# Order of the work at the end of a sparsemax attention, the layer norm behind it and the router of the next stage

## The edit

The second half of stage b, the norm of stage c and the router products are put in another order on PE, ACT and DVE.

- PE: the loop of turn, values, output product for groups 4 to 7 is written out. Two turns come first, then 3 unread matmuls (each two records of L276), then the rest; the turn of the first half of the normed rows stands between output products 5 and 6, and output product 7 waits for DVE's copy of that half, since both use bank 3. Router products of groups 0 to 3, 4 and 5, and 6 and 7 stand apart, with the turn of pair 2 before all of them and that of pair 3 before the last. They go to bank 7 and no longer to 4. The 8 unread matmuls of before at this place are gone.
- ACT: the clips of groups 4 to 7 stand between the copies, and no longer ahead of them. The roots and copies of the norm stand between the copies of the attention.
- DVE: groups 0 to 3 are added, and the variance and scaling of that half follow at once. Then groups 4 and 5 are added, get their variance, and are scaled as a pair; then groups 6 and 7.
- The marks `ln_var` and `ln_std` count three steps in this norm and no longer two.

```diff
@@ -152,8 +152,8 @@
         tick = sb("tick", [P, 1])
         links = [0]
 
-        WARM_TURN, WARM_SORTED, WARM_ADDED, WARM_LN, WARM_START = 6, 14, 10, 8, 14
-        LN_BANKS = ((0, 1, 2, 3), (4, 5, 6, 7), (4, 5, 6, 7), (0, 1, 2, 3), (6, 7, 4, 5), (4, 5, 6, 7))
+        WARM_TURN, WARM_SORTED, WARM_TURNED, WARM_ADDED, WARM_LN, WARM_START = 6, 14, 3, 10, 8, 14
+        LN_BANKS = ((0, 1, 2, 3), (4, 5, 6, 7), (7, 3, 4, 5), (0, 1, 2, 3), (6, 7, 4, 5), (4, 5, 6, 7))
 
         def link(eng, ins):
 
@@ -174,6 +174,10 @@
 
         def dve_stats(dve, g):
             return dve.bn_stats(stats[:, g, :], x[:, g, :])
+
+        def ln_mark(k, half):
+
+            return 2 * k + half + 1 + (k > 2)
 
         def dve_variances(dve, half):
 
@@ -186,11 +190,34 @@
         def dve_scale(dve, k, half):
 
             gs = slice(4 * half, 4 * half + 4)
-            dve.wait_ge(ln_std, 2 * k + half + 1)
+            dve.wait_ge(ln_std, ln_mark(k, half))
             link(dve, dve.reciprocal(rstd[:, gs], std[:, gs]))
             for g in range(4 * half, 4 * half + 4):
                 dve.tensor_scalar(z[:, g, :], x[:, g, :], mv[:, g, 0:1], rstd[:, g:g + 1],
                                   ALU.subtract, ALU.mult).then_inc(ln_z, 1)
+
+        def dve_variances_pair(dve, j):
+
+            for g in (2 * j, 2 * j + 1):
+                i = dve.bn_aggr(mv[:, g, :], stats[:, g, :])
+            link(dve, i)
+            gs = slice(2 * j, 2 * j + 2)
+            dve.tensor_scalar(veps[:, gs], mv[:, gs, 1], EPS, None, ALU.add).then_inc(ln_var, 1)
+
+        def dve_scale_pair(dve, j):
+
+            dve.wait_ge(ln_std, 4 + j)
+            gs = slice(2 * j, 2 * j + 2)
+            link(dve, dve.reciprocal(rstd[:, gs], std[:, gs]))
+            for g in (2 * j, 2 * j + 1):
+                dve.tensor_scalar(z[:, g, :], x[:, g, :], mv[:, g, 0:1], rstd[:, g:g + 1],
+                                  ALU.subtract, ALU.mult).then_inc(ln_z, 1)
+
+        def act_std_pair(act, j):
+
+            act.wait_ge(ln_var, 4 + j)
+            gs = slice(2 * j, 2 * j + 2)
+            act.activation(std[:, gs], veps[:, gs], ACT.Sqrt).then_inc(ln_std, 1)
 
         def zT_out(k, j):
 
@@ -239,7 +266,7 @@
 
         def act_std(act, k, half):
 
-            act.wait_ge(ln_var, 2 * k + half + 1)
+            act.wait_ge(ln_var, ln_mark(k, half))
             gs = slice(4 * half, 4 * half + 4)
             act.activation(std[:, gs], veps[:, gs], ACT.Sqrt).then_inc(ln_std, 1)
 
@@ -254,9 +281,9 @@
                 if (k, half) not in ((1, 1), (3, 1)):
                     act_zT(act, k, half)
 
-        def pe_turn_z(pe, k, half):
-
-            for j in (2 * half, 2 * half + 1):
+        def pe_turn_z(pe, k, half, js=(0, 1)):
+
+            for j in (2 * half + i for i in js):
                 pe.wait_ge(ln_z, G * k + 2 * j + 2)
                 for g in (2 * j, 2 * j + 1):
                     for dt in range(DT):
@@ -675,7 +702,40 @@
             attend(0, 4)
             pe.wait_ge(q["sorted"], 64)
             pe_keep_warm(pe, WARM_SORTED, 7)
-            attend(4, G)
+            turn(4)
+            turn(5)
+            pe_keep_warm(pe, WARM_TURNED, 7)
+            values(4)
+            turn(6)
+            values(5)
+            project(4)
+            turn(7)
+            values(6)
+            project(5)
+            pe_turn_z(pe, 2, 0)
+            values(7)
+            project(6)
+            pe.wait_ge(ln_zT_dve, 5)
+            project(7)
+
+        def pe_router_c(pe):
+
+            def logits(gs):
+                for g in gs:
+                    for k in range(DT):
+                        i = pe.matmul(bank[7][:, g * E0:g * E0 + E0], zT[:, k, g * P:g * P + P], c_gate[:, k, :],
+                                      start=(k == 0), stop=(k == DT - 1))
+                return i
+
+            wait_weights(pe, 2)
+            pe_turn_z(pe, 2, 1, (0,))
+            pe_wait_zT(pe, 2, 0)
+            logits(range(4))
+            pe.wait_ge(ln_zT_act, 6)
+            logits((4, 5))
+            pe_turn_z(pe, 2, 1, (1,))
+            pe.wait_ge(ln_zT_dve, 6)
+            logits((6, 7)).then_inc(r_logit, 1)
 
         V_BANK = (4, 5, 7, 6, 6, 7, 4, 5)
 
@@ -870,6 +930,11 @@
             for g in range(4):
                 logits_out(g)
 
+            def clip(g):
+
+                act.wait_ge(q["lowered"], g + 1)
+                act.activation(S[:, g, :], S[:, g, :], ACT.Relu).then_inc(q["probs"], 1)
+
             def prepare(t):
 
                 if t == 0:
@@ -926,10 +991,26 @@
                                     logits_out(g)
                         steps += 1
                     src, dst = dst, (sort_b if dst is sort_a else sort_a)
-                for g in range(4 * half, 4 * half + 4):
-                    act.wait_ge(q["lowered"], g + 1)
-                    act.activation(S[:, g, :], S[:, g, :], ACT.Relu).then_inc(q["probs"], 1)
-            act_attend(act, 1, 4, G)
+                if half == 0:
+                    for g in range(4):
+                        clip(g)
+            clip(4)
+            clip(5)
+            act_turned(act, 1, 4)
+            clip(6)
+            act_turned(act, 1, 5)
+            clip(7)
+            act_values_out(act, 1, 4)
+            act_turned(act, 1, 6)
+            act_std(act, 2, 0)
+            act_values_out(act, 1, 5)
+            act_turned(act, 1, 7)
+            act_values_out(act, 1, 6)
+            act_zT(act, 2, 0)
+            act_values_out(act, 1, 7)
+            act_std_pair(act, 2)
+            act_zT(act, 2, 1)
+            act_std_pair(act, 3)
 
         def act_keys_queries_e(act, c, n, o):
 
@@ -1133,8 +1214,30 @@
                     tau_g = stat.rearrange("p (w r v h) -> p w r v h", r=2, v=2, h=H // 2)[:, g // 2, :, g % 2, :]
                     dve.tensor_tensor(s_g, s_g, tau_g[:, :, :, None].broadcast_to([P, 2, H // 2, L]),
                                       ALU.subtract).then_inc(q["lowered"], 1)
-            for g in range(G):
-                dve_residual(dve, 1, g)
+
+            def added(g):
+
+                dve.wait_ge(q["out"], g + 1)
+                dve.tensor_tensor(x[:, g, :], bank[g % 4][:, 0:D], x[:, g, :], ALU.add).then_inc(q["added"], 1)
+                dve.wait_ge(q["added"], g + 1)
+                return dve_stats(dve, g)
+
+            for g in range(4):
+                i = added(g)
+            link(dve, i)
+            dve_variances(dve, 0)
+            dve_scale(dve, 2, 0)
+            for j in (2, 3):
+                for g in (2 * j, 2 * j + 1):
+                    i = added(g)
+                link(dve, i)
+                if j == 3:
+                    dve.memset(tick[:, :], 0.0).then_inc(x_done, 1)
+                dve_variances_pair(dve, j)
+                if j == 2:
+                    dve_zT(dve, 2, 0)
+                dve_scale_pair(dve, j)
+            dve_zT(dve, 2, 1)
 
         ROPE_SWAP = [i ^ 1 for i in range(32)]
 
@@ -1318,15 +1421,7 @@
                 sp.dma_start(x[:, gs, :], acc_dram.rearrange("(g p) d -> p g d", p=P)[:, gs, :]).then_inc(loaded_x[half], 16)
 
         def pe_stage_c(pe):
-            wait_weights(pe, 2)
-            pe_turn_z(pe, 2, 1)
-            pe_wait_zT(pe, 2, 0)
-            pe_wait_zT(pe, 2, 1)
-            for g in range(G):
-                for k in range(DT):
-                    i = pe.matmul(bank[4][:, g * E0:g * E0 + E0], zT[:, k, g * P:g * P + P], c_gate[:, k, :],
-                                  start=(k == 0), stop=(k == DT - 1))
-            i.then_inc(r_logit, 1)
+            pe_router_c(pe)
 
             def shared(c):
 
@@ -1512,7 +1607,7 @@
 
             link(dve, dve.memset(c_sc[0:32, :], 0.0))
             dve.wait_ge(r_logit, 1)
-            logits = bank[4][:, 0:P].rearrange("p (g e) -> p g e", g=G)
+            logits = bank[7][:, 0:P].rearrange("p (g e) -> p g e", g=G)
             m_b, r_b = (t[:, :, None].broadcast_to([P, G, E0]) for t in (c_m, c_r))
             link(dve, dve.tensor_reduce(c_m, logits, AX_X, ALU.max))
             dve.tensor_tensor(c_p, logits, m_b, ALU.subtract).then_inc(r_sub, 1)
@@ -2294,9 +2389,9 @@
                 if k == 2:
                     pe.wait_ge(c_added, 16 * E0)
                     pe_keep_warm(pe, WARM_ADDED, 1)
-                if k in (0, 1, 2, 4):
+                if k in (0, 2, 4):
                     pe_turn_z(pe, k + 1, 0)
-                    if k in (1, 4):
+                    if k == 4:
                         pe_keep_warm(pe, WARM_LN, LN_BANKS[k + 1][3])
                 if k == last and k < 5:
                     pe_turn_z(pe, k + 1, 1)
@@ -2311,7 +2406,7 @@
             act.activation(brow[0:1, :], brow_raw, ACT.Copy).then_inc(bias_set, 1)
             for k in stages:
                 (act_stage_a, act_stage_b, act_stage_c, act_stage_d, act_stage_e, act_stage_f)[k](act)
-                if k in (0, 1, 2):
+                if k in (0, 2):
                     act_layernorm(act, k + 1)
 
         @block.vector
```

## What the kernel has to compute

```python
x = x + _L0_xattn_ref(_layernorm(x), ctx_1024, ...)          # stage a
x = x + _L0_attn_ref(_layernorm(x), w_attn, b_attn, ...)     # stage b: 16 heads, causal, sparsemax, output product
x = x + _L0_ffn_ref(_layernorm(x), gate_w, Wg, Wu, Wd, ...)  # stage c: 16 experts and a shared one
...                                                          # stages d, e, f
# in stage b
att = jnp.einsum('bhqd,bhkd->bhqk', q, k) * (1.0 / math.sqrt(hd))
att = sparsemax_lastdim(jnp.where(causal[None, None], att, -jnp.inf))   # maximum(z - tau, 0)
y = jnp.einsum('bhqk,bhkd->bhqd', att, v)
y.transpose(0, 2, 1, 3).reshape(B, T, C) @ w_proj + b_proj
# in stage c
scores = jax.nn.softmax(flat_x @ gate_w.T, axis=-1).T
topk_weight, topk_idx = jax.lax.top_k(scores, C)                # C = 128 of 1024 rows for each of 16 experts
```

## The kernel as it stood

| | |
|---|---|
| median of 3 runs | 882.21 us (878.65 to 882.87) |
| the profiled execution, its own time | 882.66 us |
| its span | 880.7 us, mean granted TensorE clock 0.957 |
| busy: PE, DVE, ACT, POOL | 90%, 66%, 44%, 33% of the span |
| chain that ended last, by engine | PE 73%, DVE 18%, ACT 4%, issue 3% |

### One profiled run, no edit

One profiled execution on the slowest core, in us unless ns is written; L12 is line 12 of the kernel. 1 busy time (PEld: TensorE's weight loads), 2 busy tenths in 40 slices (PEclk: granted clock), 3 DMA queues, 4 the chain that ended last, 5 costly groups with the idle time before them and its releaser, 6 DMA issues.

```text
span 880.7 us, 13873 instructions
## 1 busy us (share of the span) xinstructions
PE 794.9 (90%) x5418; PEld 642.8 (73%) x5418; DVE 583.6 (66%) x1104; ACT 384.5 (44%) x718; POOL 288.8 (33%) x245
## 2 busy tenths in 40 slices
PE   6988628888899999996899999997998999999998
PEld 4555317744688888885798988875675698998988
DVE  6554999569687888764465556547775484939381
ACT  3323523324267777751565546552444531304040
POOL 4000880013721211112565646571334232323200
PEclk9999957889999999998999999998999999999999
DMA  9940000094468999927143333200003210101001
GB/s 341 420 179 34 1 0 1 2 395 178 125 259 317 343 343 342 315 54 257 41 172 135 121 119 111 107 1 1 28 3 116 76 47 29 32 38 49 1 1 48
DMA packets 23586, 114.09 MB, mean 130 GB/s; under 512 B 2497, under 2 KB 9953, under 8 KB 11745
## 3 DMA queue, kind: packets, MB, share of 16 engines
q1 hardware_dynamic: 20450, 109.02, 32.8%
q0 software_dynamic: 3072, 4.20, 2.4%
HBM read 107.97 MB, written 5.24 MB: 129 GB/s over the span
## 4 chain that ended last, share of the span: by engine, by line
PE 73%; DVE 18%; ACT 4%; issue 3%; DMA 1%; POOL 0%; DVEq 0%; ACTq 0%; POOLq 0%
PE psum L135 37%; PE psum L1708 6%; PE psum L1410 3%; DVE arena L1114 2%; PE psum L1744 2%; DVE f_hT_hi L2224 2%; PE psum L1754 2%; PE psum L2091 2%; PE psum L686 2%; PE psum L1395 1%; PE psum L1720 1%; DVE arena L1537 1%; DVE arena L1113 1%; DVE arena L1538 1%; PE psum L1683 1%
## 5 line engine op out<-in xcount | busy, mean ns | idle before, releaser
L1510 DVE TENSOR_TENSOR we_lo<-arena,we_hi 128x1024 fp32r<-128x1024 f32 x80 | 96.0, 1218 | 21.7 <-ACT we_hi L1461 21.7
L2185 ACT ACTIVATE arena<-psum,bcol 128x512 f32<-128x512 f32 x64 | 44.0, 689 | 114.4 <-PE psum L135 88.3
L1461 ACT ACTIVATE we_hi<-arena 128x1024 fp32r<-128x1024 f32 x80 | 80.8, 1056 | 0.0
L135 PE MATMUL psum<-f_w_lo,f_hT_hi 128*128 128x256 f32 x256 | 72.4, 283 | 0.0
L135 PE MATMUL psum<-f_w_hi,f_hT_hi 128*128 128x256 f32 x256 | 72.4, 283 | 0.0
L135 PE MATMUL psum<-f_w_hi,f_hT_lo 128*128 128x256 f32 x256 | 72.3, 283 | 0.0
L1635 POOL DMA_INDIRECT acc_rows<-w_even,arena x16 | 26.6, 1662 | 126.1 <-DMA acc_rows<-w_even,arena 97.2
L1708 PE MATMUL psum<-arena 128*128 128x257 f32 x256 | 62.5, 387 | 1.0 <-DVE arena L1927 0.9
L2076 POOL CAST f_w_hi<-arena 128x2048 fp32r<-128x2048 f32 x8 | 16.0, 1996 | 138.1 <-PE psum L135 59.8
L2226 DVE TENSOR_TENSOR f_hT_lo<-arena,f_hT_hi 128x512 fp32r<-128x512 f32 x64 | 57.2, 894 | 2.2
L135 PE MATMUL psum<-we_hi,c_xgT_hi 128*128 128x512 f32 x128 | 53.8, 420 | 3.4 <-DVE c_xgT_lo L1564 3.4
(11 more groups left out here) (295 smaller groups left out, 2161.3 us busy)
## 6 DMA issues: line engine op xcount, KB each, us to landing
arena<-in_ctxT SPq DMA_DIRECT2D x16, 1028.0 KB, 9.0
arena<-in_ctx SPq DMA_DIRECT2D x16, 1024.0 KB
arena<-in_we_g SPq DMA_DIRECT2D x16, 1024.0 KB, 7.8
arena<-in_we_u SPq DMA_DIRECT2D x16, 1024.0 KB, 10.4
arena<-in_we_d SPq DMA_DIRECT2D x16, 1024.0 KB, 4.9
arena<-in_f_w SPq DMA_DIRECT2D x8, 1024.0 KB, 4.9
arena<-in_ctx_last SPq DMA_DIRECT2D x8, 512.0 KB
w_odd<-in_w SPq DMA_DIRECT2D x1, 2048.0 KB, 21.4
```

Source lines behind the costliest of these rows:

```text
L135: r = pe.matmul(o, lhsT[i][at_l], rhs[j][at_r], start=(start and n == 0), stop=(stop and n == 2))
L1461: act.activation(we_part(we_hi[e % 2], i), we_part(we[e % 3], i), ACT.Copy).then_inc(c_whi, 1)
L1510: dve.tensor_tensor(we_part(we_lo[e % 3], i), we_part(we[e % 3], i), we_part(we_hi[e % 2], i).bitcast(F32), ALU.subtract).then_inc(c_wlo, 1)
L2185: act.activation(f_tmp[c % 2], bank[c % 4][:, :], ACT.Gelu, bias=bcol[:, K_BE1 + e * 8 + m:K_BE1 + e * 8 + m + 1]).then_inc(f_gel, 1)
```

## Measured

The kernel needs nearly the same time, 0.45% less.

| | before | changed |
|---|---|---|
| median (lowest to highest), us | 879.69 (877.36 to 883.84), 16 runs | 875.66 (871.67 to 878.96), 16 runs |
| ratio, 95% interval | | 0.9955, 0.9936 to 0.9973 |
| span of the profiled execution, us | 880.7 | 876.1 |

The changed kernel is 4.0 us faster; by the interval of the ratio 2.4 to 5.6 us. Where the change acts, 6.3 us are won.

A forecast was written before the change was run, and what follows sets the result against it. One chain through attention, norm, router products, softmax, top-128 and experts was taken to set the end. Router split 2.8, last turn 0.45 and z 3.6 us sum to 6.8, less 0.6 for waits: 6.2, so 876.0 us, range 872.5 to 880.0.

The forecast's parts named there:

- the larger chance: For the whole kernel: 0.70 on faster by over 0.5%, against 0.24 within 0.5% and 0.06 slower by over 0.5%.
- the attention's tail: Last groups of the attention: the last output product should end some 1.2 us sooner, from clock and idle less added work.
- all behind it should shift by as much: After the last router product: everything later moves by the full gain, expert weights being loaded long before they are read.
- Splitting the router products: Behind the last copy of zT: only groups 6 and 7 remain, about 0.95 of 3.73 us, so 2.8 us go.
- The last turn: On PE before the last router products: the turn is half as long, 0.45 of 0.89 us.
- The 8 unread matmuls ahead of the last turn: On PE before the last turn: their 3.46 us were no cost of their own, as z came after them.
- The last rows of `z`: Norm output, ready at 175.59 us before: about 3.6 us sooner, some 2.4 from DVE and 1.2 from the output product.
- What DVE does behind the last output product: Norm on DVE: only a pair to aggregate and scale, no zT copy in between, some 2.4 us less.
- the three unread matmuls: New on PE in the attention's tail: counted as 1.3 us of added work against the gain there.
- The 0.6 us taken off for waits in the new order: Deducted from the sum, mainly for ACT's root for groups 4 and 5 standing behind the last values copy.
- Clock kept by the three unread matmuls in the tail: A follow-up's theory: without them the clock is 0.50 after 158 us, up to 2.5 us more, stretch 27 to 28.
- The way to a slower kernel: Gaps on PE keep the clock at 0.50 through the tail, costing about 9 us: 885 us; slower by over 0.5%, 0.06.

## Review

### Why the prediction was right in the stretch and too large for the whole

**The forecast: 6.2 us off, 876.0 us. Measured: 875.66 us, but 4.0 us off.** The forecast counted from 882.21 us, the median of three runs; over 16 runs the kernel before takes 879.69. The time fits in part because of that. The ratio, 0.9955, is a gain of just under 0.5%, and the larger chance had gone to more than that.

**The main cause of the gain: work taken from behind the last output product and the last copy.** From the thresholds of the sparsemax to the top-128 the change saves 6.27 us (33.20 to 26.93), and 6.5 in a second profile. With the router products put back together behind the last copy, 2.3 us of it were gone. With the second half of the norm put back into one step of four groups, and the router products of these groups together behind it, 2.6 us were gone, of which some 1.5 us were a lower granted clock and some 1.1 us the work itself. With the attention's tail alone in the new order, 2.2 us were won in the same stretch; there the granted clock, 0.50 from 160 to 165 us in the kernel before, was 1.00. These overlap and are not to be added.

**The step that failed: "all behind it should shift by as much".** It does as far as the experts, 5.7 us at the top-128 and 6.1 us at their end. Behind them, where `x` is read back from memory and normed for the next stage, 2.8 us are lost: 0.9 in that reload, 1.7 in the second query product behind it, 0.3 elsewhere. The change makes TensorE's program 5 matmuls shorter (8 unread ones gone, 3 new), and a packet of the instruction queue that came 7.1 us ahead of the reload of `x` now comes 0.9 us into it. The reload takes 4.68 us instead of 3.81, and the second query product runs partly at half clock, 5.42 us instead of 3.73. With 8 small unread matmuls added at an idle place, and nothing else, the packet was 7.1 us ahead again, the reload 3.80 us, the query product 3.73 us, and the kernel ran at 0.9923 of the kernel before, 6.8 us (0.9888 to 0.9957, which overlaps the interval of the changed kernel).

In all nine profiles the packet and the long reload go together: four with the packet in the reload took 4.68 to 5.67 us, five without it 3.80 to 3.85. How the packet slows it is argued, not shown: 1.6% of 16 engines over the 4.8 us window is 1.2 us on one DMA engine, and the reload is spread over all of them. The Trainium skill says under "DMA: Bandwidth & Descriptors", Queues, rings and completion order, that each DMA engine takes turns between its queues packet by packet; the 0.87 us of longer reload agree with a wait behind one such packet. Under "Runtime: NRT & Kernel Launch", Instruction fetch mechanics, it says that an engine's instructions are refilled in blocks of 16 KiB and that "The cost of crossing a 16 KiB boundary is one DMA tail-bump, mostly hidden." The packets of 0.02 MB here agree with the size. The cost was not hidden here: 0.9 us in two profiles, 1.6 and 1.9 in two others. So the packet answers for 0.9 of the 2.8 us. Why the second query product ran partly at half clock in both profiles of the changed kernel, and at full clock (3.73 and 3.74 us) in the two other kernels with a long reload, stays open, and it is the larger part.

**Splitting the router products, forecast 2.8 us: right, at full clock.** They took 3.73 us behind the last copy and take 1.08 there now, 2.65 less; in a second profile, and in one with the longer program, they took 1.90, 1.83 less. On the kernel before, dividing them alone won only 0.2 us: the second half ran partly at half clock, 3.07 us instead of 1.83. A part that wins with the rest can win nothing alone.

**The last turn, forecast 0.45 us: right**, 0.50 us instead of 0.89.

**The 8 unread matmuls ahead of the last turn, put at no cost "as z came after them": misread.** In the kernel before they ended at 176.06 us and the last rows of `z` were ready at 175.59, so the last turn came some 0.5 us late. In the changed kernel 24 router products stand in that place and end at 173.45 us, 0.4 us behind `z`, so this moves the sum by nothing.

**The last rows of `z`, forecast 3.6 us sooner: measured 3.1.** What DVE does behind the last output product got shorter by 2.4 us, as forecast (5.0 to 2.6). The miss is in the attention's tail, forecast 1.2 us sooner, measured 0.7 (its last output product ended 16.9 us behind the thresholds and now ends after 16.2). The mis-sized term is the three unread matmuls, put at 1.3 us; they ran at half clock and took 2.09, and the two turns ahead of them took 1.97 us instead of 1.26. TensorE had waited 2.5 us before these turns, and 0.8 us in a later profile. In two later profiles at full clock, one of them with the longer program, the three took 1.3 us and the tail ended 14.9 us behind the thresholds.

**The 0.6 us taken off for waits in the new order** has no counterpart beside these terms: measured, they add up to 2.65 + 0.39 + 3.08 = 6.12 us, and the stretch gained 6.27. That the forecast of 6.2 us meets it so closely is in part luck: the deduction made up for shortfalls in the terms, 0.5 us in the rows of `z` above all.

**Clock kept by the three unread matmuls in the tail: they didn't do it.** Left out, the clock was 1.00 from 155 to 165 us all the same, and the stretch was 24.68 us, 1.9 to 2.3 less. Of that some 0.95 us are the matmuls themselves, read at equal clock; the rest is a difference of the granted clock elsewhere in the stretch. The half clock of before, 0.50 from 160 to 165 us, is gone in each of the seven profiles with the clips between the copies; that this order does it, by keeping TensorE busy, is argued and not shown by itself.

**The way to a slower kernel**, gaps in the new order that hold the clock at 0.50 through the whole tail, did not come. Its milder form did, behind the tail: the last router products took 1.90 us instead of 1.08 in a second profile of the changed kernel, where the granted clock was 0.63 from 170 to 175 us.

### What to carry to other kernels

Where several engines take turns on rows in groups, make the last group's share behind the last wait small: norm it by itself, and put the products of the earlier groups ahead of its turn. Compare two traces at several landmarks behind the change, not only at its end; a gain that shrinks far away from it has a cause of its own there. When an instruction count changes, look at where the packets of the instruction queue fall against short transfers that everything waits for; a few instructions more at an idle place may move one away.

### What the runs showed of the hardware that was not expected

- One packet of the instruction queue in the reload of 1 MB goes with 4.7 to 5.7 us instead of 3.8. The packet's own time goes with it: 1.2 and 1.3 us of one engine in the two reloads of 4.7 us (1.6% of 16 engines over windows of 4.8 and 5.0 us) and 2.4 and 2.7 us in those of 5.40 and 5.67 us (2.7% over 5.6 us, 2.8% over 6.0 us).
- In the kernel with TensorE's program 4 matmuls shorter the packet stays some 7 us ahead of the reload; in those with 5 and 8 fewer it starts 0.9 to 1.0 us behind the end of the last scatter. These kernels also differ in other instructions, waits among them, so the step between 4 and 5 is not shown by itself.
- The same products took 1.08 and 1.90 us in two profiles of one kernel, with granted clocks of 1.00 and 0.63 from 170 to 175 us. A local gain of 1 us can be hidden by that in a single profile.
